# A decoder layer on one core: the first batch's gain and bias behind its transposes, eight buffers for the first two batches' squares, and the order of the front written anew

## The chip, the core and the metric

The kernel runs on 1 core of a Trainium2 chip. The metric is the device time of one execution in microseconds (us), as the median of several runs; lower is better. Five engines have their own instruction queues and meet only at semaphores: TensorE (PE; its weight loads are PEld), VectorE (DVE), ScalarE (ACT), GpSimd (POOL) and SyncE (SP), which here only issues DMAs.

## The reference, cut to what matters

Sixteen batches of 256 tokens with 256 channels pass through three sub-layers, each followed by a layer norm.

```python
x = _layernorm(x + attn(x))          # attn: n = norm(x)*g + b;  p = relu(q k^T)^2;  x + p v   (k: 1024 rows, 4 heads of 64)
x = _layernorm(x + xattn(x, ctx))    # 16 heads of 16: softmax(Q K^T/4 + bias(frac)) V Wo + bo
x = _layernorm(x + ffn(x))           # 256 -> 1024 -> 256, relu, a rank-4 term of one of 8 experts per token
```

In `attn` the queries are the tokens themselves, scaled by `ln_g` and shifted by `ln_b` after the norm, and the keys are a weight matrix of 1024 rows. So one batch gives 16 score tiles of 128 x 512 (8 chunks of keys by 2 pairs of heads), each of which is passed through a relu, squared, and multiplied with the values.

## The kernel before, in words

All arithmetic is float32. TensorE gets most operands in two parts, a high one (`...h`, `...H`, written by ScalarE with a copy that rounds) and a low one (`...l`, `...L`, written by VectorE as the difference); products of high and low parts are summed in PSUM. Weights are loaded by SP into three staging regions of `STG` and split in that way before use; a region is loaded again only after its last low part is done, so the loads of `kT`, `q`, `i0`, `g` (region 0), `v`, `o`, `p0`, `lb` (region 1) and `k`, `i1`, `p1`, `wb` (region 2) form three chains. `bias_o` multiplies the value bias with the raw `o` weights on TensorE, and its result is added to `boB` (semaphore `s_bof`); `p0` may be loaded only after that, because it overwrites region 1.

One batch goes through these steps, whose names appear in the rows:

- `stats`, `rsqrt`, `centred`: mean and variance of `XG`, and the normed tokens into `XN`. `gain` multiplies `XN` by `ln_g` and adds `ln_b`, each broadcast over the partitions (`gB`, `bB`), on POOL; for batch 0 the same is done by `first_gain` on DVE. `xnT` transposes `XN` into a bank. `skh` (ACT) and `skl` (DVE) write its high and low parts into `SK` (for batch 1 into two slices of `IH`), with the low part of one pair of heads beside the high part of the other, so that one matmul takes both.
- `scores` u = 0 to 15: two matmuls (`KH`, `KL`) into one of three rotating banks (0, 1, 2). `relu` (ACT) empties the bank into one of six buffers `R`; `square` squares it in place, on POOL, or on DVE for every second tile of batches 0 and 1 (for every eighth tile later). `av` j = 0 to 3 multiplies four squared tiles with the values `VS` in 16 matmuls into bank 7 and frees their buffers.
- `heads_out` (`OT`), `otT`, `y1` (the residual), `stats`/`rsqrt` "b", `x1`, the transposes of `X1`, `X1H`/`X1L`, `qp`; beside them `kp` and `vp` from the context (`CT`, `CH`, `CL`). `restack` sends queries and keys with six DMAs into `QS`, from which `logits` takes its operands.
- 16 heads: `logits`, `biased` (DVE), `exps` (ACT, into `P`), `turn` (transposes on TensorE), `turned` (ACT, into `STG`), `values`. Then `rcT`, `op`, `x2`, the gate and the two feed-forward matmuls, `y3`, and the last norm into `XO`, which is stored.

There is no scheduler. Each engine's program is built by walking a grid of ticks `g`; `due(g, first, count, step, early, late)` says at which tick a step of batch b is written (`early` moves it for batch 0, `late` for batch 15, 640 ticks are one batch), and steps of the load phase have ticks of their own (`if g == -1020`). A tick is a place in the queue, never a time: an engine takes its instructions in that order, and waits where a semaphore is not yet there. The batches are thus interleaved: while batch b is in its heads, the scores of batch b+2 and the feed-forward part of batch b-1 run.

`filler(count, bank)` writes `count` multiplications of the identity by itself into a bank nobody reads; each is one instruction of the program and two matmuls in the trace. There are 112 of them in the front (before and during batches 0 and 1) and 20 at the end.

```python
def relu(b, u):
    g = 16 * b + u
    act.wait_ge(s_sc, g + 1)
    act.wait_ge(s_av, (g - 6) // 4 + 1)
```

Of the kernel before, what the change touches and what calls it, by code (L numbers as in the profile page):

```python
# [5 lines left out]
def decoder_layer(nc, a, out):  # L6
# [13 lines left out]
    with ctx:  # L20
# [22 lines left out]
        bvc = sb("bvc", [128, 2])  # L43
        gate_b = sb("gate_b", [40, 1])
# [63 lines left out]
        d_small, d_ln, d_v, d_gate = sem("dsmall"), sem("dln"), sem("dv"), sem("dgate")  # L108
# [112 lines left out]
        def _(eng):  # L221
# [23 lines left out]
            def xnT(b):  # L245
# [3 lines left out]
                pe.wait_ge(s_xb, b + 1)  # L249
# [6 lines left out]
            def scores(b, u):  # L256
# [3 lines left out]
                pe.wait_ge(s_wlo["kT"], 1)  # L260
                pe.wait_ge(s_skl, 2 * b + 2)
# [4 lines left out]
            def av(b, j):  # L266
# [4 lines left out]
                for u in range(4 * j, 4 * j + 4):  # L271
                    c, h = unit(u)
                    for d in range(2):
                        o = 64 * h + 32 * d
                        m = eng.matmul(pA[o:o + 32, :], VS[:, c, 32 * d:32 * d + 32], R[(16 * b + u) % NR][:, :],  # L275
# [207 lines left out]
            for g in GRID:  # L483
                if g == -1236:
                    pe.wait_ge(s_id, 1)
                    filler(28, pV)
                if g == -1199:
                    pe.wait_ge(s_id, 1)
                    filler(11, pV)
                if g == -1087:  # L490
                    pe.wait_ge(s_id, 1)
                    filler(10, pV)
                if g == -866:
                    pe.wait_ge(s_id, 1)
                    filler(6, pV)
                if g == -718:
                    pe.wait_ge(s_id, 1)
                    filler(6, pV)
                if g == -589:
                    pe.wait_ge(s_id, 1)  # L500
                    filler(6, pV)
                if g == -520:
                    pe.wait_ge(s_id, 1)
                    filler(6, pV)
                if g == -446:
                    pe.wait_ge(s_id, 1)
                    filler(2, pV)
                if g == -303:
                    pe.wait_ge(s_id, 1)
                    filler(9, pV)  # L510
                if g == -235:
                    pe.wait_ge(s_id, 1)
                    filler(2, pV)
                if g == -224:
                    pe.wait_ge(s_id, 1)
                    filler(4, pV)
                if g == -6:
                    pe.wait_ge(s_id, 1)
                    filler(6, pV)
                if g == 72:  # L520
                    pe.wait_ge(s_id, 1)
                    filler(6, pV)
                if g == 110:
                    pe.wait_ge(s_id, 1)
                    filler(2, pV)
                if g == 111:
                    pe.wait_ge(s_id, 1)
                    filler(3, pV)
                if g == 267:
                    pe.wait_ge(s_id, 1)  # L530
                    filler(5, pV)
                if g == 10134:
# [824 lines left out]
```

## Time and profile before

| what | value |
|---|---|
| median of 3 runs | 884.58 us (884.21 to 885.94) |
| the profiled execution | 885.28 us, of which its span 883.5 us |
| TensorE busy (matmul) | 865.3 us, 98% |
| VectorE, ScalarE, GpSimd busy | 757.6, 714.0, 585.7 us |
| first instruction of the scores | at 14.09 us |
| first logits | at 62.62 us |
| last matmul | starts at 876.87 us |

The span counts from the first to the last recorded instruction; 1.8 us of the execution lie outside it. A busy TensorE is not TensorE at its peak, and fillers count as busy.

### The profile page before, as it was taken

What the parts mean: (1) busy time and instruction counts of PE and PEld (TensorE: products, weight loads), DVE (VectorE), ACT (ScalarE), POOL (GpSimd) and SP (SyncE); (2) the same over time, 40 slices, a digit from 0 to 9 for tenths busy, and PEclk for the clock granted to TensorE, in tenths of its full rate; (3) what the DMA queues carried; (4) which work ended last, traced back from release to release, by engine and by line L of the source; (5) the groups of instructions that cost most, each with busy time, mean ns of one, the idle gap of its engine ahead of it and who ended that gap; (6) DMA issues with size and microseconds to landing.
All of it is one profiled execution on the core that took longest, in us unless ns stands there. A gap on an engine that the chain in (4) does not pass through costs nothing.

```text
span 883.5 us, 21150 instructions
## 1 busy us (share of the span) xinstructions
PE 865.3 (98%) x7276; PEld 697.1 (79%) x7276; DVE 757.6 (86%) x2158; ACT 714.0 (81%) x1949; POOL 585.7 (66%) x762
## 2 busy tenths in 40 slices
PE   8999899999999999999999999999999999999897
PEld 8676667878778787877878787787778778788796
DVE  5678889889998898989889898988989888799953
ACT  4659889888888988888898888889798888878841
POOL 5577777777767777776777676667768676644411
PEclk9999999999999999999999999999999999999999
DMA  6323221222231222223122222312212321232200
GB/s 163 99 63 69 47 57 35 43 46 43 52 74 45 43 51 42 55 55 61 44 43 51 41 55 58 58 43 43 56 36 55 60 55 32 37 55 52 34 14 24
DMA packets 40028, 46.17 MB, mean 52 GB/s; under 512 B 10257, under 2 KB 27153, under 8 KB 39922
## 3 DMA queue, kind: packets, MB, share of 16 engines
q1 hardware_dynamic: 39922, 44.82, 24.9%
q8 instruction: 59, 0.97, 0.5%
q14 instruction: 47, 0.39, 0.1%
HBM read 15.42 MB, written 4.19 MB: 22 GB/s over the span
## 4 chain that ended last, share of the span: by engine, by line
PE 92%; ACT 6%; DVE 1%; issue 1%; DMA 0%; POOLq 0%; POOL 0%; DVEq 0%; ACTq 0%
PE bank L275 13%; PE bank L379 12%; PE bank L449 10%; PE bank L231 10%; PE bank L392 7%; PE bank L263 7%; PE bank L370 7%; PE bank L264 6%; PE bank L348 3%; PE bank L481 3%; ACT P L674 2%; PE bank L459 2%; PE bank L329 2%; PE bank L309 2%; PE bank L354 2%; ACT STG L599 2%
## 5 line engine op out<-in xcount | busy, mean ns | idle before, releaser
L1116 POOL TENSOR_SCALAR U<-DP,alph 128x512 f32<-128x512 f32 x256 | 193.6, 757 | 123.3 <-DVE NM L893 67.2
L1098 POOL TENSOR_TENSOR R<-R 128x512 f32<-128x512 f32 x212 | 225.2, 1063 | 50.5 <-ACT R L620 50.2
L674 ACT ACTIVATE P<-T,NM 128x256 f32<-128x256 f32 x512 | 256.6, 512 | 2.0 <-DVE NM L893 2.0
L886 DVE SCALAR_TENSOR_TENSOR bank<-DN,alph,bank 128x512 f32<-128x512 f32 x256 | 190.2, 743 | 30.5 <-PE bank L370 27.9
L893 DVE CUSTOM_DVE_ANT_0 T<-bank,U 128x256 f32<-128x256 f32 x512 | 197.0, 422 | 8.9
L620 ACT ACTIVATE R<-bank 128x512 f32<-128x512 f32 x256 | 151.7, 597 | 39.6 <-PE bank L264 33.1
L599 ACT ACTIVATE STG<-bank 128x512 f32<-128x512 f32 x256 | 152.5, 596 | 35.8 <-PE bank L379 34.6
L379 PE MATMUL bank<-ident,P 128*128 128x128 f32 x1024 | 156.0, 275 | 7.4 <-ACT STG L599 6.8
L379 PEld LDWEIGHTS bank<-ident,P 128*128 128x128 f32 x1024 | 118.2, 140 | 31.2 <-ACT P L674 13.5
L275 PE MATMUL bank<-R,VS 128*32 128x512 f32 x1024 | 121.9, 593 | 0.0
L370 PE MATMUL bank<-QS 128*128 128x256 f32 x512 | 110.2, 296 | 1.0 <-DVE NM L893 1.0
L263 PE MATMUL bank<-SK,KH 128*128 128x512 f32 x240 | 104.9, 437 | 0.7 <-DVE SK L836 0.4
L674 ACT ACTIVATION_READ_ACCUMULATOR P<-T,NM 128x1 f32 x512 | 103.9, 203 | 0.0
L370 PEld LDWEIGHTS bank<-QS 128*128 128x128 f32 x512 | 82.6, 189 | 21.8 <-issue 13.0
L264 PE MATMUL bank<-SK,KL 128*128 128x512 f32 x240 | 95.1, 396 | 0.0
L231 PE MATMUL bank<-WPh,IH 128*128 128x256 f32 x256 | 78.1, 305 | 0.0
L449 PE MATMUL bank<-X2H,WIh 128*128 128x256 f32 x256 | 75.9, 297 | 0.0
L449 PE MATMUL bank<-X2H,WIl 128*128 128x256 f32 x256 | 72.3, 282 | 0.0
L449 PE MATMUL bank<-X2L,WIh 128*128 128x256 f32 x256 | 72.2, 282 | 0.0
L231 PE MATMUL bank<-WPh,IL 128*128 128x256 f32 x256 | 72.1, 281 | 0.0
L231 PE MATMUL bank<-WPl,IH 128*128 128x256 f32 x256 | 71.9, 281 | 0.0
L275 PEld LDWEIGHTS bank<-R,VS 128*32 128x32 f32 x1024 | 32.1, 110 | 50.1 <-issue 40.4
(172 smaller groups left out, 1889.9 us busy)
## 6 DMA issues: line engine op xcount, KB each, us to landing
QS<-QK SPq DMA_DIRECT2D x384, 64.0 KB, 2.4
XG<-in_x SPq DMA_DIRECT2D x16, 256.0 KB, 3.1
CT<-in_ctxT SPq DMA_DIRECT2D x16, 256.0 KB, 2.9
out<-XO SPq DMA_DIRECT2D x16, 256.0 KB, 2.5
FK<-in_frac SPq DMA_DIRECT2D x16, 128.0 KB, 3.2
STG<-in_wiT SPq DMA_DIRECT2D x2, 512.0 KB, 5.2
STG<-in_woT SPq DMA_DIRECT2D x2, 512.0 KB, 3.7
STG<-in_kT SPq DMA_DIRECT2D x2, 256.0 KB, 6.5
```

The lines of the kernel that those rows point to most:

```text
L231: i = eng.matmul(o, x, y, start=(first and j == 0), stop=(last and j == 2))
L263: eng.matmul(bank[:, :], KH[:, c * 128:c * 128 + 128], both, start=True, stop=False)
L275: m = eng.matmul(pA[o:o + 32, :], VS[:, c, 32 * d:32 * d + 32], R[(16 * b + u) % NR][:, :], start=(c == 0), stop=(c == 7), skip_group_chec ...
L370: i = eng.matmul(L[:, q * 256:q * 256 + 256], QS[G % 2][:, 0, n % 4, q * 128:q * 128 + 128], QS[G % 2][:, 1, n % 4, :], start=True, stop=True)
L379: i = eng.transpose(pT[:, k * 256 + q * 128:k * 256 + q * 128 + 128], P[n % NP][:, q * 256 + k * 128:q * 256 + k * 128 + 128], ident[:, :])
L449: eng.matmul(o, w[:, k, cs], x[:, k, :], start=(i + k + j == 0), stop=False, skip_group_check=True)
L599: eng.activation(hi, src, ACT.Copy).then_inc(done, 1)
L674: eng.activation(P[n % NP][:, cs], T[n % NT][:, cs], ACT.Exp, bias=NM[:, n % 8, q:q + 1], scale=-1.0, accum_out=SU[n // 16 % 2][:, q, seat ...
L886: eng.scalar_tensor_tensor(out=L[:, :], in0=dn[:, :], scalar=alph[:, 16 + h:17 + h], in1=L[:, :], op0=ALU.mult, op1=ALU.add).then_inc(s_t1, 1)
L893: eng.tensor_tensor_reduce(out=t[:, cs], in0=L[:, cs], in1=u[:, cs], scale=-1.0, scalar=BIG, op0=ALU.add, op1=ALU.min, accum_out=NM[:, n % ...
L1098: eng.tensor_tensor(r[:, :], r[:, :], r[:, :], ALU.mult).then_inc(s_sqp, 1)
L1116: eng.tensor_scalar(U[n % NU][:, :], dp[:, :], alph[:, h:h + 1], 0.0, ALU.mult, ALU.add).then_inc(s_u, 1)
```

## The change

Five things are changed.

1. **The first batch's gain and bias.** `xnT(0)` now transposes the bare normed tokens. After the transposes channels lie on partitions, so gain and bias are two numbers per partition: a new host array `ln_gbT` (128 x 4) is loaded into `gbT`, and `first_gain` is two `tensor_scalar` instructions on DVE that read the bank and write `XN` again, now in its transposed form. `skh(0)` and `skl(0)` read `XN` in place of the bank. `gB` and `bB` are loaded later, for the batches after it.
2. **Finer waits.** The low part of the keys `KL` is made in two halves, and `scores` waits for the half it reads, and for the pair of heads it reads.
3. **Eight buffers for the squares of batches 0 and 1.** `XO` and `X2b` serve as seventh and eighth buffer until batch 1's squares are used up; from batch 2 on it is six again. Their first proper use waits for that.
4. **The context of batch 0 (`CT`) is loaded, and copied, earlier.**
5. **New places**: nearly all ticks of the load phase and nearly all `early=` values of batch 0; 86 fillers in the front in place of 112, 13 at the end in place of 20. The ticks of the other batches are as they were.

```diff
+        gbT = sb("gbT", [128, 4])
+        def slot_of(n):
+            if n >= 32:
+                return n % NR
+            return n % 8
+        def rect(n):
+            if slot_of(n) >= NR:
+                return (XO, X2b)[slot_of(n) - NR][:, :, :].rearrange("p t c -> p (t c)")
+            return R[slot_of(n)][:, :]
+        slot_free, user = {}, {}
+        for n in range(16 * NB):
+            slot_free[n] = user.get(slot_of(n), -4) // 4 + 1
+            user[slot_of(n)] = n
...
-                pe.wait_ge(s_wlo["kT"], 1)
-                pe.wait_ge(s_skl, 2 * b + 2)
+                pe.wait_ge(s_wlo["kT"], 1 + c // 4)
+                pe.wait_ge(s_skl, 2 * b + h + 1)
...
-                if g == -1236:
+                if g == -1738:
                     pe.wait_ge(s_id, 1)
-                    filler(28, pV)
-                if g == -1199:
+                    filler(17, pV)
+                if g == -1138:
+                    pe.wait_ge(s_id, 1)
+                    filler(8, pV)
...
                 if g == 10922:
                     pe.wait_ge(s_ot, NB)
-                    filler(7, pA)
+                    filler(6, pA)
...
+                if b == 0:
+                    turned = XN[:, :, :].rearrange("p h t -> p (h t)")
+                    act.wait_ge(s_xg, 2)
...
-                act.wait_ge(s_av, (g - 6) // 4 + 1)
-                eng.activation(R[g % NR][:, :], bank_of["sc", b, u][:, :], ACT.Relu).then_inc(s_relu, 1)
+                act.wait_ge(s_av, slot_free[g])
+                eng.activation(rect(g), bank_of["sc", b, u][:, :], ACT.Relu).then_inc(s_relu, 1)
...
             def first_gain():
-                gb = gB[:, :].unsqueeze(1).to_broadcast([128, 2, 256])
-                bb = bB[:, :].unsqueeze(1).to_broadcast([128, 2, 256])
-                dve.wait_ge(d_ln, 32)
-                dve.wait_ge(s_x0, 2)
-                eng.tensor_tensor(XN[:, :, :], XN[:, :, :], gb, ALU.mult).then_inc(s_xg, 1)
-                dve.wait_ge(s_xg, 1)
-                eng.tensor_tensor(XN[:, :, :], XN[:, :, :], bb, ALU.add).then_inc(s_xb, 1)
+                bank = bank_of["xnT", 0, 0]
+                dve.wait_ge(s_xnT, 1)
+                dve.wait_ge(d_lnT, 16)
+                for hp in range(2):
+                    eng.tensor_scalar(XN[:, hp, :], bank[:, hp * 256:hp * 256 + 256], gbT[:, hp:hp + 1],
+                                      gbT[:, 2 + hp:3 + hp], ALU.mult, ALU.add).then_inc(s_xg, 1)
...
-                if g == -502:
+                if g == -693:
                     weight("p0", WP[0][:, 0:4, :], view(1024, 1, 128, 4))
...
             load_x(0)
-            spread(gB[:, :], a["ln_g"], d_ln)
-            spread(bB[:, :], a["ln_b"], d_ln)
+            eng.dma_start(gbT[:, :], a["ln_gbT"]).then_inc(d_lnT, 16)
```

What the new ticks do to the queues is shown at three places. The first is DVE at the start of the program, from the normed tokens of batch 0 to the low parts of its queries. Before:

```order
L819 TENSOR_SCALAR XN<-XG0,SMa 128x256 [waits s_rsa]
L819 TENSOR_SCALAR XN<-XG0,SMa 128x256
L827 TENSOR_TENSOR XN<-XN,gB 128x512 [waits s_x0,s_dln]
L829 TENSOR_TENSOR XN<-XN,bB 128x512 [waits s_xg]
L799 TENSOR_TENSOR KL<-STG,KH 128x1024 [waits s_whikT]
L836 TENSOR_TENSOR SK<-bank0,SK 64x512 [waits s_skh]
L836 TENSOR_TENSOR SK<-bank0,SK 64x512
```

And of the change, at the same place:

```order
L832 TENSOR_SCALAR XN<-XG0,SMa 128x256 [waits s_rsa]
L832 TENSOR_SCALAR XN<-XG0,SMa 128x256
L812 TENSOR_TENSOR KL<-STG,KH 128x512 [waits s_whikT]
L840 TENSOR_SCALAR XN<-bank0,gbT 128x256 [waits s_dlnT,s_xnT]
L840 TENSOR_SCALAR XN<-bank0,gbT 128x256
L812 TENSOR_TENSOR KL<-STG,KH 128x512
L850 TENSOR_TENSOR SK<-XN,SK 64x512 [waits s_skh] x2
```

The gain stands behind the transposes and behind the first half of `KL`.

The second place is ACT during batch 0's scores (`R0` to `R5` are relus into the buffers; `WIh`, `WPh` and the other `W..h` are high parts of weights, with the load they wait for in brackets). Before, from the fourth tile's relu:

```order
L620 ACTIVATE R3<-bank1 128x512 [waits s_sc]
L620 ACTIVATE R4<-bank0 128x512 [waits s_sc]
L620 ACTIVATE R5<-bank1 128x512 [waits s_sc]
L599 ACTIVATE WIh<-STG 128x1024 [waits s_dwi1]
L620 ACTIVATE R0<-bank2 128x512 [waits s_av,s_sc]
L620 ACTIVATE R1<-bank0 128x512 [waits s_sc]
L620 ACTIVATE R2<-bank1 128x512 [waits s_sc]
L620 ACTIVATE R3<-bank2 128x512 [waits s_sc]
L620 ACTIVATE R4<-bank0 128x512 [waits s_av,s_sc]
```

And of the change, from the sixth tile's relu (`XO` and `X2b` are the two new buffers):

```order
L633 ACTIVATE R5<-bank0 128x512 [waits s_sc]
L633 ACTIVATE XO<-bank1 128x512 [waits s_sc]
L609 ACTIVATE Wqh<-STG 128x512 [waits s_dwq,s_wqs]
L633 ACTIVATE X2b<-bank2 128x512 [waits s_sc]
L633 ACTIVATE R0<-bank0 128x512 [waits s_av,s_sc]
L609 ACTIVATE WIh<-STG 128x1024 [waits s_dwi1]
L633 ACTIVATE R1<-bank1 128x512 [waits s_sc]
L609 ACTIVATE Woh<-STG 128x512 [waits s_dwo]
L633 ACTIVATE R2<-bank2 128x512 [waits s_sc]
L633 ACTIVATE R3<-bank1 128x512 [waits s_sc]
L609 ACTIVATE WPh<-STG 128x1024 [waits s_dwp0]
L633 ACTIVATE R4<-bank2 128x512 [waits s_av,s_sc]
```

The relu that waits for freed buffers is the ninth and not the seventh, and the copy of `p0`'s weights, which stood behind batch 0, now stands ahead of its thirteenth relu (the last row).

The third place is SP, the loads from `WqT` on. Before:

```order
L1203 DMA STG<-in_WqT 128x2x256 [waits s_wlokT]
L1203 DMA STG<-in_WoT 128x2x256 [waits s_wlov]
L1196 DMA FK<-in_frac 128x256
L1203 DMA STG<-in_wiT 128x1024 [waits s_wlok]
L1203 DMA STG<-in_woT 128x4x256 [waits s_bof,s_wloo]
L1203 DMA STG<-in_woT 128x4x256 [waits s_wloi1]
L1191 DMA CT<-in_ctxT 128x2x256
L1203 DMA STG<-in_wiT 128x1024 [waits s_wloq]
```

And of the change:

```order
L1221 DMA STG<-in_WqT 128x2x256 [waits s_wlokT]
L1221 DMA STG<-in_wiT 128x1024 [waits s_wlok]
L1221 DMA STG<-in_WoT 128x2x256 [waits s_wlov]
L1221 DMA STG<-in_wiT 128x1024 [waits s_wloq]
L1221 DMA STG<-in_woT 128x4x256 [waits s_bof,s_wloo]
L1214 DMA FK<-in_frac 128x256
L1221 DMA STG<-in_woT 128x4x256 [waits s_wloi1]
```

`WoT` has moved behind the first `wiT`, the second `wiT` ahead of `p0` (the first `woT`), and `CT` out of this stretch to a place behind `XG1`, ahead of `gB` and `bB`.

On TensorE eight of batch 0's scores now stand ahead of the first `av` (nine before, five of them behind `bias_o`), and `bias_o` stands behind the eleventh score. From the first logits to the end the order of the queues is as before, apart from the fillers and some neighbours that change places among the steps of batches 0 and 1.

## Rows read from the trace of the kernel before

**Rows 1.** The page: busy time by engine, and the chain that ended last.

```profile
PE 865.3 (98%) x7276; PEld 697.1 (79%) x7276; DVE 757.6 (86%) x2158; ACT 714.0 (81%) x1949; POOL 585.7 (66%) x762
...
PE 92%; ACT 6%; DVE 1%; issue 1%; DMA 0%; POOLq 0%; POOL 0%; DVEq 0%; ACTq 0%
```

**Rows 2.** Windows: stretch, length, busy us of PE, PEld, DVE, ACT, POOL, clock, DMA.

```profile
15.00:40.00 25.00, 24.59 (x174) 16.58 (x176) 15.73 (x25) 15.63 (x26) 14.73 (x14) 1.00 0.37 118
...
183.00:235.00 52.00, 52.00 (x444) 42.09 (x443) 46.85 (x136) 44.53 (x124) 37.30 (x48) 1.00 0.23 44
```

**Rows 3.** The same windows of the fillers (L481) alone: PE and PEld.

```profile
15.00:40.00 25.00, 9.32 (x72) 8.65 (x72) 1.00 0.37 118
40.00:62.00 22.00, 4.57 (x36) 4.47 (x37) 1.00 0.28 64
```

**Rows 4.** Timeline of the start: start, us, engine, line, operation, [idle before, releaser].

```profile
1.51 9.31 PE L481 MATMUL bank<-ident 128*128 128x128 f32 x56 [1.51 <-POOL ident L1121]
...
9.82 1.06 ACT L599 ACTIVATE KH<-STG 128x1024 fp32r<-128x1024 f32 x1 [7.82 <-DMA STG<-in_kT]
...
14.09 0.47 PE L263 MATMUL bank<-SK,KH 128*128 128x512 f32 x1 [0.38 <-DVE SK L836]
...
18.36 0.67 PE L241 MATMUL bank<-STG,bvc 128*128 128x256 f32 x2
```

**Rows 5.** DMA issues: tile, engine, count, KB each, median us to landing.

```profile
STG<-in_kT SPq DMA_DIRECT2D x2, 256.0 KB, 6.5
...
STG<-in_WoT SPq DMA_DIRECT2D x1, 256.0 KB, 3.6
...
STG<-in_woT SPq DMA_DIRECT2D x2, 512.0 KB, 3.7
...
bB<-in_ln_b SPq DMA_DIRECT2D x1, 128.0 KB, 5.4
```

**Rows 6.** One line each: relu, squares on POOL, squares on DVE (ns min/median/max).

```profile
L620 ACT ACTIVATE R<-bank x256: 570/597/627, 14.8 to 766.6; 128x512 f32<-128x512 f32 x128
...
L1098 POOL TENSOR_TENSOR R<-R x212: 1030/1041/1486, 15.5 to 769.2; 128x512 f32<-128x512 f32 x106
...
L842 DVE TENSOR_TENSOR R<-R x44: 659/688/1809, 19.6 to 768.1; 128x512 f32<-128x512 f32 x44
```

**Rows 7.** Timeline of batch 0: first and last `av`, `y1`, `restack`, first logits.

```profile
22.36 1.92 PE L275 MATMUL bank<-R,VS 128*32 128x512 f32 x16
...
39.07 1.92 PE L275 MATMUL bank<-R,VS 128*32 128x512 f32 x16
...
42.67 0.69 DVE L848 SCALAR_TENSOR_TENSOR XG<-XG,bank 128x512 f32<-128x512 f32 x1
...
56.13 3.92 SPq L1220 DMA_DIRECT2D QS<-QK  x6
...
62.62 0.48 PE L370 MATMUL bank<-QS 128*128 128x256 f32 x2
```

**Rows 8.** Timeline of DVE: two low parts of 128x1024, one beside a POOL square.

```profile
38.85 1.21 DVE L799 TENSOR_TENSOR WIl<-STG,WIh 128x1024 fp32r<-128x1024 f32 x1
...
39.99 2.06 DVE L799 TENSOR_TENSOR WPl<-STG,WPh 128x1024 fp32r<-128x1024 f32 x1
```

**Rows 9.** Windows of 2 us around the end of batch 0's heads.

```profile
108.00:110.00 2.00, 0.48 (x6) 0.31 (x3) 1.81 (x3) 1.95 (x7) 2.00 (x4) 0.95 0.13 22
110.00:112.00 2.00, 2.00 (x10) 1.35 (x14) 1.93 (x7) 1.82 (x7) 0.92 (x1) 0.50 0.64 102
112.00:114.00 2.00, 2.00 (x24) 0.85 (x24) 1.76 (x6) 1.53 (x5) 1.16 (x2) 0.70 0.47 77
```

**Rows 10.** Timeline of the end: `x2` of the last batch, fillers, the transposes of `X2`.

```profile
857.33 1.09 ACT L701 ACTIVATE X<-X1b,SMc 128x256 f32<-128x256 f32 x2 [5.33 <-POOL SMc L1083]
...
857.95 1.72 PE L481 MATMUL bank<-ident 128*128 128x128 f32 x14
...
859.51 0.60 PE L295 MATMUL bank<-ident,X 128*128 128x128 f32 x4
```

More of the change, by code:

```diff
@@ L538, in _ @@
                 if g == 11236:
                     pe.wait_ge(s_ot, NB)
-                    filler(3, pA)
+                    filler(1, pA)
                 if g == 11397:
                     pe.wait_ge(s_ot, NB)
-                    filler(2, pA)
+                    filler(1, pA)
                 if g == 11399:
                     pe.wait_ge(s_ot, NB)
-                    filler(6, pA)
+                    filler(5, pA)
                 for b, u in due(g, -5, 16, 39, early=-1, late=4):
                     logits(16 * b + u)
-                for b, u in due(g, 1322, 4, 25, early=1, late=761):
+                for b, u in due(g, 1322, 4, 25, early=-21, late=761):
@@ L550, in _ @@
                     ffn_in(b, u)
-                for b, u in due(g, 1323, 4, 26, early=3, late=785):
+                for b, u in due(g, 1323, 4, 26, early=-12, late=785):
                     low_rank(b, u)
-                for b, u in due(g, 1467, 8, 19, early=1, late=779):
+                for b, u in due(g, 1467, 8, 19, early=-4, late=779):
                     ffn_out(b, u)
-                for b, _ in due(g, 791, early=-49, late=-27):
+                for b, _ in due(g, 791, early=-50, late=-27):
@@ L578, in _ @@
                     turned_over("x2T", b, X2, s_x2, 2 * b + 2, s_x2T)
-                for b, _ in due(g, 1174, early=-28, late=462):
+                for b, _ in due(g, 1174, early=12, late=462):
                     gate(b)
-                for b, _ in due(g, 1245, early=-32, late=552):
+                for b, _ in due(g, 1245, early=-1, late=552):
                     gsT(b)
-                for b, _ in due(g, 1268, early=5, late=531):
+                for b, _ in due(g, 1268, early=-4, late=531):
@@ L584, in _ @@
                     uT(b)
-                for b, u in due(g, -1160, 16, 37, early=-39, late=3):
+                for b, u in due(g, -1160, 16, 37, early=22, late=3):
                     scores(b, u)
-                if g == -1236:
+                if g == -1738:
                     xnT(0)
-                if g == -593:
+                if g == -640:
                     xnT(1)
@@ L745, in _ @@
                     rb(b)
-                for b, _ in due(g, 1064, early=10, late=-39):
+                for b, _ in due(g, 1064, early=38, late=-39):
                     x2(b)
-                if g == -1479:
+                if g == -1363:
                     weight("v", W["v"][0][:, :, :], view(512, 1, 128, 2))
-                if g == -1305:
+                if g == -1249:
                     weight("k", W["k"][0][:, :, :], view(512, 2, 128, 2))
-                if g == -1020:
+                if g == -862:
@@ L1169, in _ @@
                     plus(X1b[b % 2], X1, boB, s_x1b)
-                for b, _ in due(g, 1427, early=-18, late=883):
+                for b, _ in due(g, 1427, early=-73, late=883):
                     pool.wait_ge(s_x2, 2 * b + 2)
@@ L1173, in _ @@
                     pool.wait_ge(s_xo, 2 * b)
+                    pool.wait_ge(s_av, 8)
                     plus(X2b, X2, woB, s_x2b)
-                for b, u in due(g, -1078, 16, 37, early=88, late=-33):
+                for b, u in due(g, -1078, 16, 37, early=62, late=-33):
                     if not on_dve(b, u):
@@ L1289, in _ @@
                                   f(IL[0:1, 0:2, :])).then_inc(d_lb, 16)
-                for b, u in due(g, 299, 4, 121, early=-26, late=108):
+                for b, u in due(g, 299, 4, 121, early=-225, late=108):
                     restack(4 * b + u)
@@ L1293, in _ @@
                     load_f(b)
[L1294 removed]
+                if g == -1989:
                     load_x(1)
@@ L1299, in _ @@
                     load_c(b)
-                for b, _ in due(g, 2500, early=497, late=900):
+                for b, _ in due(g, 2500, early=366, late=900):
                     sp.wait_ge(s_xo, 2 * b + 2)
```

296 lines of the change are left out of this document (146 added, 150 removed).

## The prediction

> **What bounds the kernel now.** The page comes first, and in it the busy shares and the chain that ended last: TensorE is busy 98% of the span, and the chain lies on it for 92% [rows 1]. So outside the front and the end the time is the sum of TensorE's work, which the change leaves alone. The windows by stretch show where that is so: from 183 to 235 us, one steady batch, TensorE is busy the whole 52 us and ScalarE 44.53 of them; from 15 to 40 us TensorE looks as busy, but DVE, ScalarE and POOL work only 60% of the time [rows 2]. The same windows for the fillers alone tell why: 9.32 of those 25 us, and 4.57 of the next 22, are fillers [rows 3]. Up to the first logits at 62.62 us [rows 7] TensorE is thus not the bound but waits, in disguise, for batch 0 to pass through its steps one after the other. Whatever brings the first logits forward moves everything behind them forward by as much, as long as the queues behind are in the same order and TensorE is full there. So the sum has three terms: when the first logits come, what the stretch behind them keeps of that, and the end.
>
> **The change, step by step.** I follow batch 0 through the new order, always to the thing that comes last. All clock times are from the span's start.
>
> *First scores: 14.09 to about 11.* Before, the keys' copy `KH` waited until 9.82 us for `kT` [rows 4], which landed 6.5 us after its issue; ahead of it stood `gB` and `bB`, of which the second took 5.4 us [rows 5]. With both gone, `kT` is issued about 0.5 us earlier and has 256 KB less ahead of it. If it still takes 6.5 us it lands at 9.3; if it takes 3.6 us, as `WoT` in an emptier queue [rows 5], near 6. I take 6.7, nearer to the early end, since what stood ahead is gone. `KH` takes 1.06 (to 7.8). The pieces behind it are of a square's size or smaller, 0.69 on DVE, or of a relu's, 0.6 on ScalarE [rows 6]: half of `KL` 0.7 (8.5); the gain, two instructions on half as many elements, 0.4 each (9.4; the transposes are done, since 17 fillers take 17/28 of 9.31 us [rows 4], or a little more where the first are slower); the other half of `KL` beside the first high part of the queries (10.1); the first low part 0.7 (10.8). So scores start at 11; with `kT` at 9.3 at 13.4.
>
> *First `av`: 22.36 to about 16.7.* Four relus of 0.6 from about 12 end at 14.4; two of their squares are on POOL at 1.04, two on DVE at 0.69 [rows 6], where low parts of `v` and `k` and the statistics of batch 1 stand ahead, until about 16. Before, this step had to wait for the loads of `q` and `o` and for `bias_o`, now it does not.
>
> *Last `av` of batch 0: 39.07 to about 34.4.* Here the gain shrinks, because the chain of loads is late next. `WoT` is issued behind a `wiT`, at about 15.4, and lands 3.6 us later if alone [rows 5], at 20.3 if the 512 KB ahead of it delay it as I expect. Then `bias_o` on TensorE (two pairs of 0.67 [rows 4]), `boB` (half a square's elements, 0.4) and the low part of `o` (0.7) take it to 22.8; only now may `p0` be issued, which lands 3.7 us later [rows 5], at 26.6. ScalarE's copy of it (1.06) stands **ahead of the thirteenth relu**, so this relu ends at 28.3 though its buffer is free at 25.8. Beside it batch 1's tokens are normed and scaled, transposed at 29.2, and their high and low parts take until 32. Relus 15 and 16 end at 32.2 and the last square at 32.9, batch 1's first three scores stand between, and the last `av` starts at 34.2. Eight buffers pay here: relus 7 and 8 need no `av`, and the place of the wait moves from the seventh to the ninth tile.
>
> On this step DVE's low part of `i1` comes beside POOL's gain of batch 1. A low part took 1.21 us where POOL was idle, 2.06 beside a POOL square [rows 8]. If all of such a delay is passed on, 34.2 becomes 34.6; I take 34.4, because eleven fillers ahead of batch 1's transposes cover part of it. The Trainium skill, "SBUF — State Buffer", section "Who interferes with whom", says that a DVE instruction with two SBUF inputs contends with a GpSimd instruction that reads SBUF, through one shared interface; by that rule none of it is luck, 34.6 is the number, and the forecast would be 0.2 us higher; the trace agrees with 2.06 against 1.21.
>
> *`y1`: 42.67 to about 38.2; `restack`: 56.13 to about 52.* Behind the last `av` the steps are those of before, one by one, so `y1` keeps the 4.7 and loses a little to three low parts of weights on DVE that now stand close ahead of it. The 13.5 us from there to `restack` [rows 7] I go through by what stands ahead: before, copies of `LB` and `wb` ahead of `x1` on ScalarE; now `x1` ahead of them, but `wb`, two relus, `GAh` and the keys' projection, some 3 us by their sizes, ahead of `X1H`. It comes out at 13.8.
>
> *First logits: 62.62 to 58.5.* `restack`'s six DMAs take 6.5 us from the first issue to the logits [rows 7], in the same form. TensorE has done what stands ahead of them by 58.3. **Term one: -4.1 us**, with -1.5 if two of the loads above come 2 us later, and -6 if they come as early as their rows alone allow.
>
> *Behind the logits: nothing kept back.* Fourteen fillers in place of sixteen stand there, hidden by waits for `exps`. The worst place is the end of batch 0's heads, where TensorE is busy 0.48 of 2 us, ScalarE 1.95, and right behind it the granted clock is 0.50 for 2 us, its lower level of 1.2 GHz [rows 9]. ScalarE's order around it is the same, so I let it stand. **Term two: 0**, with -3.1 if it vanishes (rival 2) and +1.6 if the clock falls once more.
>
> *The end.* The last `x2` is ready at 857.33 + 1.09 = 858.42, but the transposes start at 859.51, right behind 14 matmuls of filler, 0.12 us each [rows 10]. One filler less is two matmuls less: **term three: -0.2 us**. The other six removed at the end stand where what follows is not yet ready, so they bring nothing.
>
> The new load `gbT` has 128 rows of 16 bytes. Even `bB`, behind a full queue, took 5.4 us [rows 5]; `gbT` is issued at 1.2 and would then be there at 6.6, 2 us before it is needed, so it counts nothing.
>
> *Sum.* 885.28 (the profiled execution: span 883.5 and 1.8 outside it) - 4.1 - 0 - 0.2 = 881.0. The median of the runs is 0.7 below that execution, so 880.3.
>
> **The rivals.**
>
> 1. *Half is lost in the front.* The queues have new pairs of neighbours, and one more late load or one fall of the clock there (fewer fillers: 86 for 112) costs about 2 us: **882.4**. For it: ScalarE stands behind three loads it did not wait for so early. Against it: TensorE's longest gaps in my walk are 0.7 us, with fillers at the long waits.
> 2. *The stall at the end of batch 0's heads goes too.* Some `exps` stand earlier in ScalarE's queue. It would give back the 1.5 us of idle and what the clock costs, (1 - 0.50) and (1 - 0.70) of 2 us each, 1.6 [rows 9]: 880.3 - 3.1 = **877.2**. Against it: the rows around 108 us keep their order.
> 3. *Slower: ScalarE stands still in front of `p0`.* Its copy stands ahead of relu 13, and the load is issued at the end of a chain (`WoT`, `bias_o`, `boB`, low part of `o`). Past 27 us each us of delay is a us for relus 13 to 16, the last `av` and all behind. Slower by over 0.2% (1.8 us) needs 4.3 + 1.8 = 6.1 us: a landing later than 32.7 in place of 26.6, so `WoT` landing 9.8 us or more after its issue. For it: `kT` took 6.5 and `bB` 5.4 us behind a full queue [rows 5]. Against it: that queue is empty by then. It would give **887**.
> 4. *The change doesn't move the end.* The logits come earlier, but the next thing they need does not, and TensorE waits between 60 and 75 us for as long as was won: **884.5**. For it: ScalarE is nearly as full there as TensorE. Against it: keys, queries, values and the scores of batch 2 move with the logits in my walk.
>
> **How the numbers follow.** A measurement of this kernel can tell 0.2%, 1.8 us, from no change. My forecast (880.3; its own range 878.8 to 881.8) has 0.58, rival 1 0.16, rival 2 0.12, rival 3 0.06, rival 4 0.08. Faster than 882.8: 0.58 + 0.12 + 0.11 of rival 1 = 0.81. Within 0.2%: the rest of rival 1 and rival 4, 0.13. Slower: 0.06. The range runs from rival 2 to a little beyond rival 1, 877.2 to 883.2, and leaves out rivals 3 and 4 and the edges of the others, under 0.2.
>
> **What would show it.** In the profile after: `KH` starting near 6.7, not 9.3; first scores near 11; first `av` near 16.7; ScalarE idle before the copy of `p0`'s weights until 26.6, with the relu right behind it; last `av` near 34.4, `restack` near 52, logits near 58.5; the low clock still at the end of batch 0's heads, 4 us earlier; a steady batch of the same length. The prediction is wrong if the logits come within a us of 62.62, if TensorE's idle time between them and 180 us grows by over a us, or if the granted clock falls in the front.

## The result and the profile after

| what | before | after |
|---|---|---|
| median of 5 runs | 884.84 us (884.21 to 885.94) | 880.52 us (879.77 to 881.39) |
| ratio, 95% interval | | 0.9952 (0.9940 to 0.9964) |
| the profiled execution | 885.28 us | 879.77 us, of which its span 878.0 us |
| first logits | 62.62 us | 60.72 us |
| last matmul starts | 876.87 us | 871.38 us |

The time is 4.3 us shorter and lies 0.2 us from the forecast. The parts are not those of the forecast, though: the logits were to come 4.1 us earlier and came 1.9 us earlier, and the rest arose behind them, where the forecast had nothing. The profiles of 14 executions, below, say where.

First the page of the kernel after, busy time and chain, to be held against [rows 1]:

```profile
PE 854.7 (97%) x7210; PEld 686.1 (78%) x7210; DVE 757.7 (86%) x2159; ACT 713.8 (81%) x1949; POOL 588.0 (67%) x762
...
PE 90%; ACT 6%; SPq 1%; DMA 1%; DVE 1%; issue 1%; POOLq 0%; DVEq 0%; POOL 0%; ACTq 0%
```

The DMA queue now has 1% of the chain that it did not have before. Then the timeline of batch 0 in the kernel after, in order of time, put together from those of each engine:

```profile
6.87 1.06 ACT L609 ACTIVATE KH<-STG 128x1024 fp32r<-128x1024 f32 x1 [4.87 <-DMA STG<-in_kT]
11.15 0.47 PE L285 MATMUL bank<-SK,KH 128*128 128x512 f32 x1 [1.72 <-DVE SK L850]
16.51 1.92 PE L297 MATMUL bank<-R,VS 128*32 128x512 f32 x16
19.45 0.63 DVE L1044 TENSOR_SCALAR STG<-STG,gd 128x512 f32<-128x512 f32 x1 [3.43 <-DMA STG<-in_WqT]
20.11 0.63 ACT L609 ACTIVATE Wqh<-STG 128x512 fp32r<-128x512 f32 x1 [4.01 <-DVE STG L1044]
21.28 0.50 PE L285 MATMUL bank<-SK,KH 128*128 128x512 f32 x1 [1.71 <-ACT X2b L633]
21.85 0.62 PE L260 MATMUL bank<-STG,bvc 128*128 128x256 f32 x2
24.41 0.38 SPq L1221 DMA_DIRECT2D STG<-in_woT  x1
28.34 1.06 ACT L609 ACTIVATE WPh<-STG 128x1024 fp32r<-128x1024 f32 x1 [3.70 <-DMA STG<-in_woT]
30.98 0.60 PE L274 MATMUL bank<-ident,XN 128*128 128x128 f32 x4
36.13 1.06 PE L297 MATMUL bank<-R,VS 128*32 128x512 f32 x8
39.96 0.69 DVE L862 SCALAR_TENSOR_TENSOR XG<-XG,bank 128x512 f32<-128x512 f32 x1 [0.52 <-PE bank L307]
60.72 0.51 PE L392 MATMUL bank<-QS 128*128 128x256 f32 x2
```

Up to the first `av` the walk of the prediction is met within 0.2 us (6.7, 11, 16.7). Then `WqT` is late: DVE waits 3.43 us for it, ScalarE stands 4.01 us ahead of its copy, and from there everything is 1.6 to 2.2 us behind the walk (`p0` issued 22.8, last `av` 34.4, logits 58.5). The link is the eleventh score: it waits 1.71 us for the eighth relu, which stands behind the copy of `WqT`, and `bias_o` starts right behind it at 21.85. The DMA issues of the first 60 us show it as well, against [rows 5] (tile, count, KB each, median us to landing):

```profile
STG<-in_kT SPq DMA_DIRECT2D x2, 256.0 KB, 4.2
...
STG<-in_WqT SPq DMA_DIRECT2D x1, 256.0 KB, 7.5
STG<-in_WoT SPq DMA_DIRECT2D x1, 256.0 KB, 8.0
...
bB<-in_ln_b SPq DMA_DIRECT2D x1, 128.0 KB, 5.7
```

`kT` gained what it was expected to gain. `WoT`, 3.6 us before, took 8.0. Its queue was not emptier than before but fuller: `gB` and `bB` had moved from ahead of `kT` to a place ahead of it. It landed at 21.45, so `bias_o` waited longer for what hangs on `WqT`, by 0.4 us.

The end of batch 0's heads in the kernel after, windows as in [rows 9]:

```profile
104.00:106.00 2.00, 1.50 (x13) 1.33 (x12) 1.94 (x7) 1.95 (x5) 1.92 (x3) 1.00 0.70 142
106.00:108.00 2.00, 0.58 (x11) 0.28 (x13) 1.94 (x3) 1.98 (x6) 2.00 (x4) 1.00 0.51 80
108.00:110.00 2.00, 2.00 (x26) 1.05 (x22) 1.93 (x7) 1.71 (x7) 0.96 (x1) 1.00 0.43 67
```

The gap of TensorE is still there (0.58 of 2 us busy), 2 us earlier, but the granted clock behind it stays at its upper level (1.00, where [rows 9] have 0.50 and 0.70). Last the end, against [rows 10]: `x2`, fillers, the transposes of `X2`.

```profile
852.30 1.09 ACT L714 ACTIVATE X<-X1b,SMc 128x256 f32<-128x256 f32 x2 [5.35 <-POOL SMc L1100]
...
852.84 1.50 PE L503 MATMUL bank<-ident 128*128 128x128 f32 x12
...
854.18 0.60 PE L317 MATMUL bank<-ident,X 128*128 128x128 f32 x4
```

From `x2` to the transposes it is 1.88 us in place of 2.18.

### The profile page after: what moved, and what is told of

It is laid out like the page before. It is cut to its first block, busy times and chain, and to the rows that moved or that the text cites. A ratio compares the mean times of both kernels' runs of the same rounds, so it can differ in the third digit from the quotient of the medians.

```text
span 878.0 us, 21023 instructions
## 1 busy us (share of the span) xinstructions
PE 854.7 (97%) x7210; PEld 686.1 (78%) x7210; DVE 757.7 (86%) x2159; ACT 713.8 (81%) x1949; POOL 588.0 (67%) x762
## 4 chain that ended last, share of the span: by engine, by line
PE 90%; ACT 6%; SPq 1%; DMA 1%; DVE 1%; issue 1%; POOLq 0%; DVEq 0%; POOL 0%; ACTq 0%
PE bank L297 13%; PE bank L401 12%; PE bank L471 10%; PE bank L250 10%; PE bank L414 7%; PE bank L392 7%; PE bank L285 6%; PE bank L286 6%; PE bank L370 3%; ACT P L687 2%; PE bank L481 2%; PE bank L351 2%; PE bank L331 2%; PE bank L376 2%; ACT STG L609 2%; PE bank L317 1%
## 5 line engine op out<-in xcount | busy, mean ns | idle before, releaser
L1115 POOL TENSOR_TENSOR R<-R 128x512 f32<-128x512 f32 x208 | 222.0, 1068 | 41.8 <-ACT R L633 41.7
L633 ACT ACTIVATE R<-bank 128x512 f32<-128x512 f32 x248 | 146.9, 597 | 23.8 <-PE bank L286 21.9
L297 PE MATMUL bank<-R,VS 128*32 128x512 f32 x992 | 118.5, 593 | 0.0
L414 PE MATMUL bank<-STG,VV 128*32 128x256 f32 x1024 | 68.4, 385 | 1.4 <-ACT STG L609 1.4
```

What stands on the lines that cost most here:

```text
L1115: eng.tensor_tensor(r, r, r, ALU.mult).then_inc(s_sqp, 1)
```

## The experiments

All ratios are against the kernel before, run on the same chip, with a 95% interval.

**1. The places in memory.** The two profiles differ in a stretch in which no instruction was moved: from the first `av` of batch 5 to that of batch 14 the kernel before took 461.82 us, the kernel after 460.98. `gbT` is declared among the small tiles, and each tile behind it lies 32 bytes further. Four kernels ask whether that counts. Two are the kernel before with an unused tile there, of 32 bytes or of 64:

```diff
         bvc = sb("bvc", [128, 2])
+        spare = sb("spare", [128, 4])     # b_pad64: [128, 16]
```

Two are the kernel after with `gbT` declared elsewhere, ahead of `QK` (`a_gbT_mid`, shown) or behind the last tile (`a_gbT_last`):

```diff
-        gbT = sb("gbT", [128, 4])
...
+        gbT = sb("gbT", [128, 4])
         QK = sb("QK", [128, 4, 2, 256], f32r)
```

> The kernel before with a spare tile of 128 x 4 where the change puts gbT, never used, so that every tile declared behind it lies 32 bytes further. Theory of the places in memory: the matmuls of the later batches take on average a little less time there, the period of a steady batch falls from 51.31 to 51.22 us as in the changed kernel, and the time falls by 1.0 us, to 883.8. Rival, the period differs from one execution to the next by itself: period 51.31, time 884.8, the same as before within 0.3 us.

> The changed kernel with gbT declared as the last tile, so that all others lie where they lay before the change. Theory of the places in memory: period 51.31 us again, and 1.0 us slower than the changed kernel, 881.5. Rival: period 51.22, time 880.5.

> The changed kernel with gbT declared between CL and QK: the tiles up to CL lie where they lay before the change, those from QK on where the changed kernel has them. Worked out from the mean spacing of each kind of matmul in the two profiles: the feed-forward matmuls and those on VV and AO became shorter by about 0.23 us per batch, those on R, X1H, X1L, CH and CL longer by about 0.14. Theory of the places in memory, with each tile's place counting for itself: period about 51.09 us and 878.4. If it is not the single tile's place that counts but the distance between tiles, the period is anything between 51.1 and 51.4. Rival (chance from execution to execution): 51.22 and 880.5.

The first `av` of batches 5 and 14 in the timeline of the kernel before:

```profile
228.04 1.90 PE L275 MATMUL bank<-R,VS 128*32 128x512 f32 x16
...
689.86 1.90 PE L275 MATMUL bank<-R,VS 128*32 128x512 f32 x16
```

The same two in the kernel before with 32 bytes of spare:

```profile
227.63 1.90 PE L276 MATMUL bank<-R,VS 128*32 128x512 f32 x16
...
688.61 1.90 PE L276 MATMUL bank<-R,VS 128*32 128x512 f32 x16
```

In the kernel after:

```profile
224.24 1.90 PE L297 MATMUL bank<-R,VS 128*32 128x512 f32 x16
...
685.22 1.90 PE L297 MATMUL bank<-R,VS 128*32 128x512 f32 x16
```

And in the kernel after with `gbT` ahead of `QK`:

```profile
223.45 1.90 PE L297 MATMUL bank<-R,VS 128*32 128x512 f32 x16
...
682.51 1.90 PE L297 MATMUL bank<-R,VS 128*32 128x512 f32 x16
```

A ninth of each distance is the period: 51.313, 51.220, 51.220 and 51.007 us; with `gbT` last it is 51.313 again. Every profile of one layout gives the same to 0.001 us, whatever the order of the front, so it is the layout and not the execution. The times agree: `b_pad32` 0.9988 (0.9980 to 0.9997), `a_gbT_last` 0.9960 (0.9948 to 0.9972), `a_gbT_mid` 0.9923 (0.9911 to 0.9935) with 877.27 us. So some 1 us of the 4.3 comes from 32 bytes that nobody meant (1.1 by `b_pad32`, 0.7 by `a_gbT_last` against the kernel after), and a better layout is worth 2 to 3 us more.

> The kernel before with a spare tile of 128 x 16 in place of 128 x 4, so that every tile behind it lies 64 bytes further and not 32. Theory, what counts is whether a tile starts at a multiple of 64 bytes or halfway between two: a shift by 64 restores that for all tiles, and the period of a steady batch is that of before, 51.31 us, against 51.22 with 32 bytes. Rival, what counts is the distance to the tiles that do not move (the weights and keys ahead of the spare tile), whatever the 64 bytes: the period is neither 51.31 nor 51.22.

One run of `b_pad64`, 884.5 us against 884.86, with a period of 51.206 us: neither value of the theory. That a start at a multiple of 64 bytes is what counts is refuted by this one profile. Its rival, the distance to the tiles that do not move, fits and was not tried further: what does count is open.

**2. The queue ahead of `WqT`.**

```diff
                 if g == -1103:
-                    spread(gB[:, :], a["ln_g"], d_ln)
-                    spread(bB[:, :], a["ln_b"], d_ln)
...
                     staged("o", 512, 128, 2, col(a["WoT"]))
+                    spread(gB[:, :], a["ln_g"], d_ln)
+                    spread(bB[:, :], a["ln_b"], d_ln)
```

> The changed kernel with the loads of gB and bB moved from ahead of the ten small loads and WqT to behind WoT. Theory, the queue ahead of WqT is what cost half of the expected gain: WqT is issued 0.95 us earlier with 256 KB less ahead of it and lands near 17.2 us in place of 19.4, p0 is issued near 22.4 in place of 24.41, the first logits come near 59.0 in place of 60.72, and the time is 878.8. Rival, WqT is late because of the small pieces of the ten other loads and not because of gB and bB: it lands 0.5 us earlier or less, and the time is 880.3. Second rival, the front is bound by batch 1's gain on GpSimd, which then waits for gB and bB: logits 60.7 or later.

878.46 us, 0.9940 (0.9926 to 0.9954). The DMA issues of this kernel:

```profile
STG<-in_WqT SPq DMA_DIRECT2D x1, 256.0 KB, 3.1
STG<-in_WoT SPq DMA_DIRECT2D x1, 256.0 KB, 4.1
```

And its timeline of batch 0:

```profile
16.23 0.63 ACT L609 ACTIVATE Wqh<-STG 128x512 fp32r<-128x512 f32 x1 [0.35 <-DVE STG L1044]
26.23 1.06 ACT L609 ACTIVATE WPh<-STG 128x1024 fp32r<-128x1024 f32 x1 [3.78 <-DMA STG<-in_woT]
28.80 0.60 PE L274 MATMUL bank<-ident,XN 128*128 128x128 f32 x4
33.99 1.06 PE L297 MATMUL bank<-R,VS 128*32 128x512 f32 x8
58.59 0.51 PE L392 MATMUL bank<-QS 128*128 128x256 f32 x2
```

`WqT` lands 4.4 us sooner after its issue, ScalarE's stand of 4.01 us shrinks to 0.35, and the logits come at 58.59: the theory holds, and `WqT`, there at 14.2, is even 3 us ahead of it. These are also the prediction's own milestones (`p0` lands 26.6, `xnT(1)` 29.2, last `av` 34.4, logits 58.5), met within 0.4 us once `WqT` is no longer late. In part that is luck: `WoT` lands at 17.3, 3 us ahead of the walk, and `bias_o` still starts only at 19.66, because it stands behind the eleventh score.

**3. The first part of the change alone**, in the kernel before: `first_gain` behind the transposes, 17 fillers ahead of them, `gB` and `bB` behind `WoT`, all other ticks as they were.

```diff
-            spread(gB[:, :], a["ln_g"], d_ln)
-            spread(bB[:, :], a["ln_b"], d_ln)
+            eng.dma_start(gbT[:, :], a["ln_gbT"]).then_inc(d_lnT, 16)
...
                     staged("o", 512, 128, 2, col(a["WoT"]))
+                    spread(gB[:, :], a["ln_g"], d_ln)
+                    spread(bB[:, :], a["ln_b"], d_ln)
```

> The kernel before with the first part of the change alone: gain and bias of batch 0 behind its transposes, gbT (declared last, so that no other tile moves) loaded in place of gB and bB, these two behind WoT, and 17 fillers in place of 28 ahead of the transposes. All other places are those of before. Theory, the loads of WqT and WoT set what follows the first scores: scores start near 11.2 us in place of 14.1, but the first av waits behind bias_o for WoT, whose issue is only 1 us earlier, so it comes near 21.4 us (22.4 and 23.4 in the two profiles of the old order), the first logits 1 us earlier than in the old order, 61.6 to 62.8, and the time is 883.3. Rival, the first scores set the front: the first logits come 3 us earlier, near 59.7, and the time is 881.4.

881.24 us, 0.9968 (0.9956 to 0.9980). TensorE in this kernel, first score, `bias_o`, first `av` and first logits:

```profile
12.56 0.47 PE L267 MATMUL bank<-SK,KH 128*128 128x512 f32 x1 [1.29 <-DVE SK L844]
...
16.75 0.60 PE L242 MATMUL bank<-STG,bvc 128*128 128x256 f32 x2
...
20.64 1.92 PE L279 MATMUL bank<-R,VS 128*32 128x512 f32 x16 [0.50 <-issue]
...
61.49 0.48 PE L374 MATMUL bank<-QS 128*128 128x256 f32 x2
```

The logits lie near the theory's range, but the time, 2.8 us less, is the rival's: the theory's 883.3 is outside the interval. Its steps were off too: scores 1.4 us later than said, first `av` 0.8 us earlier, and `bias_o` stands behind its fillers and not behind `WoT`, which landed at 16.0. Part of the gain may be that the profile of the kernel before was an early one: the two others of the old order, `b_pad32` and `b_pad64`, have their first logits at 63.76 and 63.63, so 61.49 is 1.1 to 2.3 us earlier. At the layout of before, the whole change gives 0.9960 (`a_gbT_last`) and this part 0.9968: most of what the front gained is here, and the intervals overlap.

**4. Six buffers in the kernel after.**

```diff
-            return n % 8
+            return n % NR
```

> The changed kernel with six buffers for all batches. Theory, ScalarE stands in front of the copy of WqT until 20.1 us anyway: the relu of the seventh tile then waits until the first av has ended at 18.4 in place of running at 15.5, nothing behind it moves, the first logits stay at 60.7 (within 0.5) and the time at 880.5. Rival, the eight buffers are what the front's gain comes from: logits 2 us later, time 882.5.

882.05 us, 0.9979 (0.9968 to 0.9989); ScalarE in this kernel:

```profile
18.63 0.60 ACT L633 ACTIVATE R<-bank 128x512 f32<-128x512 f32 x1 [2.95 <-PE bank L297]
...
26.75 1.08 ACT L633 ACTIVATE R<-bank 128x512 f32<-128x512 f32 x2 [4.03 <-PE bank L297]
```

The theory was right on the seventh relu (18.63, before the copy of `WqT`) and missed the next one: relus 11 and 12, which with eight buffers ran behind relu 10 with one copy between, wait for the second `av` and end at 27.8. The last `av` comes at 36.83 and the logits at 61.60, 0.9 us later, with `WqT` even a little sooner. The eight buffers are worth 0.9 us in the profiles and 2.4 us, give or take 1.5, in the times. The runs at a mean granted clock of 0.998 or more differ by the smaller figure (880.64 to 881.11 against 879.77 and 880.16); more of the twelve runs with six buffers lie below that.

**5. ScalarE's copy of `p0` behind the relus.**

```diff
-                if g == -693:
+                if g == -540:
                     weight("p0", WP[0][:, 0:4, :], view(1024, 1, 128, 4))
```

> The changed kernel with ScalarE's copy of p0's weights behind the relus of batch 0 in place of ahead of the thirteenth. Theory, batch 1's gain on GpSimd (to 30.43 us) and what hangs on it, transposes, high parts and the relus behind them, end later than the copy: relus 13 and 14 come near 24.6 in place of 29.3, but the last av of batch 0 moves by 0.4 us or less, the first logits stay near 60.7, time 880.5. Rival, ScalarE's wait for p0 sets the last av, as the prediction's walk has it: last av 1.5 us earlier, logits 59.2, time 879.0.

879.27 us, 0.9949 (0.9937 to 0.9961). The last `av` is at 36.04 (36.13 with the copy in its place) and the logits at 60.78 (60.72). Relus 13 and 14 start at 28.17, not at 24.6, since TensorE's scores stand behind the second `av`; but the point holds: the wait ahead of `p0`, which the prediction took for a link of its chain and for its rival 3, costs nothing here. What ends later is batch 1's gain on GpSimd, at 30.37, and 0.5 us behind it the eleven fillers ahead of batch 1's transposes.

This profile has the low clock. The same stretch as above, with the same busy share:

```profile
106.00:108.00 2.00, 0.57 (x7) 0.31 (x10) 1.94 (x3) 1.98 (x6) 2.00 (x4) 0.95 0.50 79
108.00:110.00 2.00, 2.00 (x18) 0.81 (x11) 1.93 (x7) 1.15 (x5) 1.01 (x1) 0.50 0.46 72
110.00:112.00 2.00, 2.00 (x14) 1.15 (x16) 1.97 (x8) 1.09 (x2) 1.07 (x2) 0.70 0.62 99
```

The step across it, from the third to the fourth `av` of batch 2, takes 12.40 us here, and 12.24 in the profile of before, against 10.80 in that of after. `b_pad32`, with before's order, has 10.74, and `b_pad64` 12.34. So the fall comes or stays away from one execution to the next, in the old order as in the new, and the 1.4 us by which the two first profiles differ there are not the change's.

**6. Both better edits together** (`a_best`: experiment 2, and `gbT` ahead of `QK`), and that with five fillers where TensorE waits at the end of batch 0's heads:

> The two edits that were faster than the changed kernel, together: gB and bB loaded behind WoT, and gbT declared between CL and QK. If they add up: first logits near 58.6 us, period 51.01 us, time 875.2. If the earlier front only meets another wait, or the period depends on more than the tiles' places: 876.5 or more.

875.77 us, 0.9906 (0.9893 to 0.9919): they add, logits at 58.54, period 51.007. Its four runs are 874.98 and 874.99 at a mean granted clock of 0.999, 876.55 and 876.76 at 0.997.

```diff
+                if g == 753:
+                    bank_free(used[ring[0]])
+                    filler(5, psum[ring[0]])
                 for b, u in due(g, 336, 4, 143, early=-12, late=3):
                     values(4 * b + u)
```

> The faster combination (gB and bB behind WoT, gbT between CL and QK) with five fillers ahead of the first batch's last product with VV, where TensorE waited 1.42 us for ScalarE; they go into the bank that the next scores take. Theory, the low granted clock after that wait, seen in the profiles of before and of p0 late and not in the others, comes or stays away from one execution to the next because of that idle time, and costs about 1.6 us where it comes: with the wait filled it comes in no execution, all times lie within 0.5 us of 875.0, none near 876.6. Rival, the low clock has another cause or place: the times spread as before, 875.0 to 876.8, and the median stays at 875.8. Second rival, the fillers end too late and push the product back: all times 0.3 us later.

875.15 us, 0.9899 (0.9883 to 0.9916), the fastest median; three runs from 875.04 to 875.20 and one of 876.80 at a clock of 0.996. In the profile the wait is 0.32 us in place of 1.42, and nothing is pushed back. The theory said that no run would lie near 876.6, and one does; with four runs a side, whether the fillers keep the clock up at that place is not settled. The profiles say that it is not the only place. The clock falls there in four of the twelve profiles without these fillers (`before`, `b_pad64`, `a_p0_late`, `a_front2`) and in neither of the two with them. But it also falls in the front: a mean of 0.59 from 11 to 13 us in `a_gbT_mid`, 0.61 there in `a_front2`, 0.53 from 33 to 35 us in `a_front2_fill`. So a low mean clock does not tell where it fell.

**7. A front with batch 1's norm earlier**, without and with those fillers, on top of `a_best`. The edit, besides 21 fillers fewer in the front, `p0` as in experiment 5 and a new tick for the low part of `o`:

```diff
-                if g == -963:
+                if g == -1055:
                     dve.wait_ge(s_skl, 2)
                     centred("a", 1, XN, XG[1], s_x0)
...
-                if g == -1068:
+                if g == -1050:
                     dve.wait_ge(s_bvo, 1)
```

> The faster combination with batch 1's norm ahead of boB on DVE, the eighth tile's square with it, p0's copy behind the relus of batch 0, and 8, 11 and 17 fillers cut to 1, 1 and 13. Theory, behind the loads the next thing that is late in the front is batch 1's gain on GpSimd, which stood idle 3.36 us before it: the gain starts near 20.8 in place of 24.2 us, xnT(1) near 25 in place of 28.8, the last av of batch 0 near 30 in place of 34.0, the first logits 3 us earlier, near 55.5, and the time is 872.5. Rival, the loads of p0, p1 and wb then hold what stands behind the last av (y1 to restack): last av near 30, logits 57.5 or later, time 874.5 or more. Second rival, fewer fillers let the granted clock fall in the front: no gain.

> The second front with the five fillers of the first kernel of this group. If both do what their theories say, they add: 0.8 us below the second front's median, 871.7, with no execution 1 us above the fastest. If the low clock has another place, the same as the second front.

876.95 us, 0.9914 (0.9899 to 0.9928), and 876.07 us, 0.9904 (0.9889 to 0.9919): neither is faster than `a_best`, and the forecast of 872.5 failed. GpSimd in the first one's timeline:

```profile
22.93 1.28 POOL L1108 TENSOR_TENSOR XN<-XN,gB 128x512 f32<-128x512 f32 x1 [0.29 <-DVE XN L832]
```

TensorE in the same timeline:

```profile
26.96 0.60 PE L274 MATMUL bank<-ident,XN 128*128 128x128 f32 x4
...
33.11 0.50 PE L285 MATMUL bank<-IH,KH 128*128 128x512 f32 x1 [2.35 <-DVE IH L850]
...
34.70 1.07 PE L297 MATMUL bank<-R,VS 128*32 128x512 f32 x8
```

And DVE:

```profile
27.83 2.06 DVE L812 TENSOR_TENSOR WIl<-STG,WIh 128x1024 fp32r<-128x1024 f32 x1
29.81 1.52 DVE L856 TENSOR_TENSOR R<-R 128x512 f32<-128x512 f32 x1
```

Batch 1's transposes did come 1.8 us earlier than in experiment 2, although this execution's first `av` was 1.8 us late (18.25 for 16.43 in `a_best`), behind a fall of the clock:

```profile
11.00:13.00 2.00, 1.35 (x3) 1.12 (x4) 1.94 (x4) 1.71 (x4) 0.26 (x1) 0.61 0.40 55
```

But the low parts of batch 1's queries stand on DVE behind a low part of 2.06 and a square of 1.52 us, both stretched beside POOL's squares, and the last `av` stands on TensorE behind batch 1's first three scores, which wait for them. The second rival, fewer fillers and so a lower clock, does not explain it: in `a_front2_fill` the clock is full up to these scores, its transposes come 3.4 us earlier than in `a_best` (28.93), and the scores do not (32.48 there):

```profile
25.50 0.63 PE L274 MATMUL bank<-ident,XN 128*128 128x128 f32 x4
...
32.55 0.50 PE L285 MATMUL bank<-IH,KH 128*128 128x512 f32 x1 [2.71 <-DVE IH L853]
```

So up to the last `av` the bound moved to DVE's queue, and the loads of `p0` and `p1`, the expected rival, were not it. Behind the last `av` that rival has a part. ScalarE in `a_front2`:

```profile
33.89 1.06 ACT L609 ACTIVATE WPh<-STG 128x1024 fp32r<-128x1024 f32 x1 [3.03 <-DMA STG<-in_woT]
```

This is the copy of `p1`; DVE's three low parts come behind it, and `y1` 4.66 us behind the last `av` in place of 3.83.

## Why the prediction was right in its number and wrong in two of its three terms

**First scores, first `av`: right** (11.15 for 11; 16.51 for 16.7).

**Last `av` of batch 0, and with it term one: too large.** The step that failed is the path of the loads. `WoT` was to land "at 20.3 if the 512 KB ahead of it delay it as I expect"; it landed at 21.45, 8.0 us after an issue at 13.45. Worse, `WqT` stood nowhere in the walk, though its copy stands ahead of the eighth relu in the order of ScalarE shown ahead of the prediction, and its load behind the ten small ones and now also behind `gB` and `bB`; it is what `bias_o` waited for in the end. Experiment 2 moves only `gB` and `bB`, both loads come early, and the logits stand at 58.59: the late loads account for it. The mechanism was that of rival 1 ("one more late load", about 2 us), which had 0.16. Against it the prediction put gaps of TensorE of 0.7 us at most; they are 1.72 us ahead of the first scores and 1.71 ahead of the eleventh. And the wait for `p0`, on which the end of the walk and rival 3 hang, costs nothing (experiment 5).

Two of the prediction's numbers do not follow from its rows, and neither enters its sum. `y1` stands 3.60 us behind the last `av` in [rows 7] and not "the 4.7"; its 38.2 goes by 3.8. And with `WoT` at 20.3, 4.9 us after its issue, rival 3 needs 11.0 us and not 9.8.

How large term one was depends on the profile it is counted from. First logits of the old order: 62.62, 63.76, 63.63, mean 63.34; of the new one, where nothing of the front but layout and `p0`'s place differs: 60.72, 59.83, 60.19, 60.78, mean 60.38. That is -3.0 us for -4.1. Whether the layout has a part in the old order's spread is not separated: each of its three profiles has another.

**Contention: right in kind, on the other engine.** In the kernel after, DVE's low part of `i1` beside batch 1's gain took 1.22 us, its undisturbed time; it was POOL's first gain instruction that took 2.74, the second, with DVE idle, 1.27. The rule of the Trainium skill, "SBUF — State Buffer", section "Who interferes with whom", by which a DVE instruction with two SBUF inputs and a GpSimd instruction that reads SBUF are in each other's way, bears on both, and the trace agrees: POOL waited here, DVE with the 2.06 us above.

**`y1` and `restack`: near, as distances.** `y1` comes 3.83 us behind the last `av` (3.8 was said), `restack` 14.23 behind `y1` (13.8), the logits 6.53 behind `restack` (6.5).

**Term two, behind the logits: wrong.** It was 0. From the first logits to the first `av` of batch 4 the old order without a fall of the clock takes 112.65 us (`b_pad32`), the new one 112.18, 112.23 and 112.06: -0.5, of which 0.4 lie ahead of the third `av` of batch 2 (38.63 and 38.17 to 38.24 from the logits on); its cause is open. The two fillers fewer there are not it: experiment 3 has all of them and takes 111.99 and 37.91. From there to the last matmul it is 700.14 in the kernel before, 698.59 with 32 bytes of spare, 700.03 with the change and the old layout, 698.48 with the change: -1.5 us are the layout, of which the prediction said nothing; it had expected a steady batch of the same length. Rival 2, the vanished clock, was half seen in the profile, but it belongs to the execution and not to the change. One of the prediction's own signs of being wrong, a fall of the clock in the front, is absent from this profile and present in that of `a_gbT_mid`, which has the same queues; there it delays the first `av` to 18.03, but not the last (35.73).

**Term three, the end: right** (-0.2). From the last `av` to the last matmul it is 102.62 for 102.83 at the old layout, 102.10 for 102.34 at the new one; from the first `av` of batch 4 to that of batch 5, 0.1 is lost again (51.40 for 51.31 at the old layout).

Together -3.0 - 0.5 - 1.5 - 0.1 = -5.1 from the profiles against -4.3 (-5.3 to -3.2) of the runs. The rest I take to be how often the clock falls (three of the five runs after lie at 0.994 to 0.996), but that is argued and not shown. So the number came out by luck: an error of +1.1 us in the front met one of -1.5 us in a place where the diff had only a tile of 16 bytes, and one of -0.5 whose cause is open.

## What to carry to other kernels

Walk the load queue like an engine: a load taken out from ahead of one transfer lands ahead of another, and each copy that waits for a load belongs in the walk, also those that were never late before. Before a gain of a few us is believed, compare a stretch in which nothing was moved, and more than one profile of the old kernel: here the layout was worth 1.5 us and one fall of the clock 1.6, and the first logits of three profiles of the old order lie 1.1 us apart. And a declaration is an edit: put a new small tile last, which keeps the layout of the others, or try its places (last was the slowest here).

## What the runs showed of the hardware that I had not expected

- The spacing of TensorE's matmuls depends on where tiles lie in SBUF. Per steady batch (438 matmul records, same instructions in the same order): 51.313 us at the old layout, 51.220 with all tiles behind `bvc` moved by 32 bytes, 51.206 by 64, 51.007 with only those from `QK` on moved by 32. TensorE shows no idle time in those stretches; single kinds of matmul differ by up to 5% in spacing, some longer and some shorter. Whether TensorE's own operands count or those of other engines was not tried.
- The granted clock after one and the same gap (0.58 and 0.57 of 2 us busy) stayed at 1.00 in one execution and fell to 0.50, its lower level of 1.2 GHz, in another, and the fall cost 1.5 to 1.6 us (12.24 to 12.40 for 10.74 to 10.80 in the step across it, order for order).
- The same 256 KB load (`WqT`) landed 3.0 to 3.3 us after its issue in the five profiles of the new order with `gB` and `bB` behind `WoT`, and 6.2 to 7.5 us after it in the five with these two loads of 128 KB ahead of it.
